# Conditioned residual maps: a ring of eight two-sample slots with 2 MB DMAs, and one 1,024-column eviction on each of two engines a sample

**Profile.** One profiled execution on the slowest core, in us unless ns is written; L12 is line 12 of the kernel. 1 busy time (PEld: TensorE's weight loads), 2 busy tenths in 40 slices (PEclk: granted clock), 3 DMA queues, 4 the chain that ended last, 5 costly groups with the idle time before them and its releaser, 6 DMA issues.

```text
span 650.0 us, 7005 instructions
## 1 busy us (share of the span) xinstructions
PE 502.8 (77%) x1280; PEld 233.2 (36%) x1280; DVE 229.4 (35%) x384; ACT 196.3 (30%) x272; POOL 128.1 (20%) x391
## 2 busy tenths in 40 slices
PE   1998978877887778778778787887788778877882
PEld 1444433333333333333333333333333333333330
DVE  0444333333333333333333333333333333333331
ACT  0343332322323232232322323223232232322321
POOL 2222122112211211121112111211221122111200
PEclk9999999999999999999999999999999999999997
DMA  8999999999999999999999999999999999999994
GB/s 358 410 426 425 427 427 427 427 427 427 427 427 427 428 427 427 427 428 427 427 427 428 427 427 427 427 427 427 427 428 427 427 427 427 427 427 427 420 413 175
DMA packets 37303, 271.67 MB, mean 418 GB/s; under 512 B 4273, under 2 KB 4274, under 8 KB 4274
## 3 DMA queue, kind: packets, MB, share of 16 engines
q1 hardware_dynamic: 18720, 137.37, 50.3%
q10 hardware_dynamic: 18578, 134.24, 49.0%
HBM read 137.38 MB, written 134.22 MB: 418 GB/s over the span
## 4 chain that ended last, share of the span: by engine, by line
DMA 82%; PE 13%; ACT 2%; issue 1%; ACTq 0%; POOLq 0%; SPq 0%; POOL 0%
DMA out_dram<-xt 55%; DMA xt<-in_x_dram 25%; PE bank L151 13%; ACT xt L212 2%; DMA bias_sb<-in_bias_dram 1%; PE comb L142 0%; SPq L96 0%; ACTq L216 0%; POOLq L113 0%; POOL map L119 0%; ACTq L215 0%; ACTq L203 0%; POOLq L115 0%; POOL map0T L117 0%; POOLq L119 0%
## 5 line engine op out<-in xcount | busy, mean ns | idle before, releaser
L151 PE MATMUL bank<-xt,both 128*128 128x512 f32 x1024 | 475.5, 607 | 122.9 <-DMA xt<-in_x_dram 122.9
L192 DVE TENSOR_SCALAR xt<-bank,bias_b 128x512 f32<-128x512 f32 x256 | 192.1, 750 | 352.7 <-PE bank L151 334.3
L151 PEld LDWEIGHTS bank<-xt,both 128*128 128x128 f32 x1024 | 185.5, 191 | 331.1 <-issue 195.2
L212 ACT ACTIVATE xt<-bank,bias_b 128x512 f32<-128x512 f32 x256 | 175.8, 687 | 414.3 <-PE bank L151 390.0
L117 POOL TENSOR_TENSOR map0T<-w0T_sb,ident 128x128 f32<-128x128 f32 x128 | 58.2, 455 | 493.5 <-issue 486.5
L142 PEld LDWEIGHTS comb<-map,map0T 128*128 128x128 f32 x256 | 48.9, 192 | 73.9 <-issue 60.3
L142 PE MATMUL comb<-map,map0T 128*128 128x128 f32 x256 | 49.9, 277 | 13.4 <-POOL map L119 13.4
L119 POOL TENSOR_TENSOR map<-w_sb,ident 128x128 f32<-128x128 f32 x128 | 58.3, 455 | 0.0
L176 DVE COPY both<-comb 128x128 f32<-128x128 f32 x128 | 37.3, 292 | 56.9 <-PE comb L142 56.9
L212 ACT ACT_TABLE_LOAD x16 | 20.5, 1283 | 29.2 <-issue 15.9
L121 POOL COPY bias_b<-bias_sb 128x1 f32 x128 | 23.8, 186 | 0.0
## 6 DMA issues: line engine op xcount, KB each, us to landing
xt<-in_x_dram SPq DMA_DIRECT2D x128, 1024.0 KB, 11.1
out_dram<-xt ACTq DMA_DIRECT2D x128, 1024.0 KB, 23.9
w_sb<-in_w_dram SPq DMA_DIRECT2D x1, 2048.0 KB, 9.5
w0T_sb<-in_w0T_dram SPq DMA_DIRECT2D x1, 1024.0 KB, 5.0
cond_sb<-in_conds_dram ACTq DMA_DIRECT2D x1, 1.0 KB
bias_sb<-in_bias_dram ACTq DMA_DIRECT2D x1, 16.0 KB, 9.6
```

Source lines behind the costliest of these rows:

```text
L151: nc.tensor.matmul(bank[j][:, :], both[:, s % PAIR, :], xt[:, s, j * CHUNK:(j + 1) * CHUNK], start=True, stop=True).then_inc(product_done, 1)
L192: nc.vector.tensor_scalar(xt[:, s, j * CHUNK:(j + 1) * CHUNK], bank[j][:, :], bias_b[:, s:s + 1], None, ALU.add).then_inc(result_ready[j], 1)
L212: nc.scalar.activation(xt[:, s, j * CHUNK:(j + 1) * CHUNK], bank[j][:, :], ACT.Identity, bias=bias_b[:, s:s + 1]).then_inc(result_ready[j], 1)
```

**Old kernel.**

| what | before |
|---|---|
| median time | 648.49 us |
| span of the profiled execution | 650.0 us |
| that execution's own time | not listed beside its span; the timed runs are 648.29 to 649.25 us |
| TensorE matmul, busy | 502.8 us (77%) |
| VectorE, busy | 229.4 us (35%) |
| ScalarE, busy | 196.3 us (30%) |
| GpSimd, busy | 128.1 us (20%) |
| bytes moved by DMA | 271.67 MB, mean 418 GB/s |
| DMA packets | 37,303, of them 4,273 under 512 B |

**Computes.**

```python
def cond0(x, weights, condition):
    W = weights[condition]
    return jnp.einsum('bct,bcd->bdt', x, W)

def cond1(x, subjects, weights, biases):
    w = weights[subjects]
    b = biases[subjects]
    out = jnp.einsum('bct,bcd->bdt', x, w)
    return out + jnp.transpose(b, (0, 2, 1))

x = x + cond0(x, L0_cond_weights, itok_B_0_15)
x = x + cond1(x, itok_B_0_31, L1_cond_weights, L1_cond_biases)
```

**Modification.** A slot now holds one sample of a ring of sixteen, and loads and stores move two neighbouring slots (2 MB) in one DMA. The semaphores that tell of loads and stores are one to a pair. The four one-bank PSUM tiles become two of 1,024 columns, `left` and `right`, each filled by two matmuls. VectorE evicts `left` and ScalarE evicts `right`, each in one instruction. The store of a pair is issued after the second sample's evictions.

```diff
@@ -27,13 +21,15 @@
     B, C, T = x.shape
     S0, S1 = w0T.shape[1], w1.shape[1]
     CHUNK = 512
-    NCH = T // CHUNK
-    SLOTS = 8
-    PAIR = 2
+    HALF = T // 2
+    SLOTS = 16
+    TURNS = B // SLOTS
     LOAD = 16
-    x_rows = x.rearrange("b c t -> (b c) t")
-    out_rows = out.rearrange("b c t -> (b c) t")
+    PAIRS = SLOTS // 2
+    x_pairs = x.rearrange("(q two) c t -> c q two t", two=2)
+    out_pairs = out.rearrange("(q two) c t -> c q two t", two=2)
     ctx = ExitStack()
     with ctx:
@@ -52,13 +48,14 @@
         bias_sb = sb("bias_sb", [C, S1])
         bias_b = sb("bias_b", [C, SLOTS])
         ident = sb("ident", [C, C])
-        map0T = sb("map0T", [C, PAIR, C])
-        map1 = sb("map1", [C, PAIR, C])
-        both = sb("both", [C, PAIR, C])
+        map0T = sb("map0T", [C, 2, C])
+        map1 = sb("map1", [C, 2, C])
+        both = sb("both", [C, 2, C])
         xt = sb("xt", [C, SLOTS, T])
-        bank = [pb(f"bank{j}", [C, CHUNK]) for j in range(NCH)]
-        comb = [pb(f"comb{j}", [C, CHUNK]) for j in range(PAIR)]
+        left = pb("left", [C, HALF])
+        right = pb("right", [C, HALF])
+        comb = [pb(f"comb{j}", [C, CHUNK]) for j in range(2)]
         cond_loaded = sem("cond_loaded")
         w0_loaded = sem("w0_loaded")
@@ -71,30 +68,29 @@
         bias_ready = sem("bias_ready")
         combined = sem("combined")
         both_ready = sem("both_ready")
-        product_done = sem("product_done")
-        result_ready = [sem(f"result_ready{j}") for j in range(NCH)]
-        x_loaded = [sem(f"x_loaded{s}") for s in range(SLOTS)]
-        stored = [sem(f"stored{s}") for s in range(SLOTS)]
+        left_done = sem("left_done")
+        right_done = sem("right_done")
+        left_out = sem("left_out")
+        right_out = sem("right_out")
+        x_loaded = [sem(f"x_loaded{q}") for q in range(PAIRS)]
+        stored = [sem(f"stored{q}") for q in range(PAIRS)]
         def starts(b):
             return isinstance(b, int) and b == 0
         block = ctx.enter_context(nc.Block())
         @block.sync
         def _(sp):
             sp.dma_start(w0T_sb[:, :, :], w0T).then_inc(w0_loaded, LOAD)
             sp.dma_start(w1_sb[:, :, :], w1).then_inc(w1_loaded, LOAD)
-            for s in range(SLOTS):
-                sp.dma_start(xt[:, s, :], x_rows[s * C:(s + 1) * C, :]).then_inc(x_loaded[s], LOAD)
-            with sp.Fori(1, B // SLOTS) as turn:
-                for s in range(SLOTS):
-                    sp.wait_ge(stored[s], turn * LOAD)
-                    sp.dma_start(xt[:, s, :], x_rows[bass.ds(turn * (SLOTS * C) + s * C, C), :]).then_inc(x_loaded[s], LOAD)
+            for q in range(PAIRS):
+                sp.dma_start(xt[:, 2 * q:2 * q + 2, :], x_pairs[:, q, :, :]).then_inc(x_loaded[q], LOAD)
+            with sp.Fori(1, TURNS) as turn:
+                for q in range(PAIRS):
+                    sp.wait_ge(stored[q], turn * LOAD)
+                    sp.dma_start(xt[:, 2 * q:2 * q + 2, :],
+                                 x_pairs[:, bass.ds(turn * PAIRS + q, 1), :, :]).then_inc(x_loaded[q], LOAD)
         @block.gpsimd
         def _(pool):
@@ -109,30 +105,26 @@
             pool.wait_ge(w1_loaded, LOAD)
             def pick(b, s):
-                p = s % PAIR
                 i0 = nc.values_load(cond_sb[0:1, 0, bass.ds(b, 1)], engines=[mybir.EngineType.Pool], min_val=0, max_val=S0 - 1,
                                     skip_runtime_bounds_check_because="conditions index the maps")
                 i1 = nc.values_load(cond_sb[0:1, 1, bass.ds(b, 1)], engines=[mybir.EngineType.Pool], min_val=0, max_val=S1 - 1,
                                     skip_runtime_bounds_check_because="conditions index the maps")
-                nc.gpsimd.tensor_tensor(map0T[:, p, :], w0T_sb[:, bass.ds(i0, 1), :], ident[:, :],
+                nc.gpsimd.tensor_tensor(map0T[:, s % 2, :], w0T_sb[:, bass.ds(i0, 1), :], ident[:, :],
                                         ALU.add).then_inc(map0_ready, 1)
-                nc.gpsimd.tensor_tensor(map1[:, p, :], w1_sb[:, bass.ds(i1, 1), :], ident[:, :],
+                nc.gpsimd.tensor_tensor(map1[:, s % 2, :], w1_sb[:, bass.ds(i1, 1), :], ident[:, :],
                                         ALU.add).then_inc(map1_ready, 1)
                 nc.gpsimd.tensor_copy(bias_b[:, s:s + 1], bias_sb[:, bass.ds(i1, 1)]).then_inc(bias_ready, 1)
             for s in range(SLOTS):
-                if s >= PAIR:
-                    pool.wait_ge(combined, s + 1 - PAIR)
+                if s >= 2:
+                    pool.wait_ge(combined, s - 1)
                 pick(s, s)
-            with pool.Fori(1, B // SLOTS) as turn:
-                first = turn * SLOTS
-                for s in range(SLOTS):
-                    pool.wait_ge(combined, first + (s + 1 - PAIR))
+            with pool.Fori(1, TURNS) as turn:
+                first = turn * SLOTS
+                for s in range(SLOTS):
+                    pool.wait_ge(combined, first + (s - 1))
                     pick(first + s, s)
         @block.tensor
         def _(pe):
@@ -143,13 +135,19 @@
                                  start=True, stop=True).then_inc(combined, 1)
             def product(b, s, turn):
-                pe.wait_ge(x_loaded[s], (turn + 1) * LOAD)
+                if s % 2 == 0:
+                    pe.wait_ge(x_loaded[s // 2], (turn + 1) * LOAD)
                 pe.wait_ge(both_ready, b + 1)
-                for j in range(NCH):
-                    if not starts(b):
-                        pe.wait_ge(result_ready[j], b)
-                    nc.tensor.matmul(bank[j][:, :], both[:, s % PAIR, :], xt[:, s, j * CHUNK:(j + 1) * CHUNK],
-                                     start=True, stop=True).then_inc(product_done, 1)
+                if not starts(b):
+                    pe.wait_ge(left_out, b)
+                nc.tensor.matmul(left[:, 0:CHUNK], both[:, s % 2, :], xt[:, s, 0:CHUNK], start=True, stop=True)
+                nc.tensor.matmul(left[:, CHUNK:HALF], both[:, s % 2, :], xt[:, s, CHUNK:HALF],
+                                 start=True, stop=True).then_inc(left_done, 1)
+                if not starts(b):
+                    pe.wait_ge(right_out, b)
+                nc.tensor.matmul(right[:, 0:CHUNK], both[:, s % 2, :], xt[:, s, HALF:HALF + CHUNK], start=True, stop=True)
+                nc.tensor.matmul(right[:, CHUNK:HALF], both[:, s % 2, :], xt[:, s, HALF + CHUNK:T],
+                                 start=True, stop=True).then_inc(right_done, 1)
             combine(0, 0)
@@ -160,14 +158,13 @@
                         if not starts(first + s):
                             pe.wait_ge(both_ready, first + s)
-                        combine(first + s + 1, (s + 1) % PAIR)
+                        combine(first + s + 1, (s + 1) % 2)
                     product(first + s, s, turn)
             group(0, False)
-            with pe.Fori(1, B // SLOTS - 1) as turn:
+            with pe.Fori(1, TURNS - 1) as turn:
                 group(turn, False)
-            group(B // SLOTS - 1, True)
+            group(TURNS - 1, True)
         @block.vector
         def _(dve):
@@ -184,38 +181,37 @@
                     if not (last and s == SLOTS - 1):
                         if not starts(b):
-                            dve.wait_ge(product_done, b * NCH)
-                        copy_map(b + 1, (s + 1) % PAIR)
+                            dve.wait_ge(right_done, b)
+                        copy_map(b + 1, (s + 1) % 2)
                     dve.wait_ge(bias_ready, b + 1)
-                    for j in range(0, NCH, 2):
-                        dve.wait_ge(product_done, b * NCH + (j + 1))
-                        nc.vector.tensor_scalar(xt[:, s, j * CHUNK:(j + 1) * CHUNK], bank[j][:, :],
-                                                bias_b[:, s:s + 1], None, ALU.add).then_inc(result_ready[j], 1)
+                    dve.wait_ge(left_done, b + 1)
+                    nc.vector.tensor_scalar(xt[:, s, 0:HALF], left[:, :], bias_b[:, s:s + 1], None,
+                                            ALU.add).then_inc(left_out, 1)
             group(0, False)
-            with dve.Fori(1, B // SLOTS - 1) as turn:
+            with dve.Fori(1, TURNS - 1) as turn:
                 group(turn, False)
-            group(B // SLOTS - 1, True)
+            group(TURNS - 1, True)
         @block.scalar
         def _(act):
             act.dma_start(cond_sb[:, :, :], conds).then_inc(cond_loaded, LOAD)
             act.dma_start(bias_sb[:, :], bias1).then_inc(bias_loaded, LOAD)
-            with act.Fori(0, B // SLOTS) as turn:
+            with act.Fori(0, TURNS) as turn:
                 first = turn * SLOTS
                 for s in range(SLOTS):
                     b = first + s
                     act.wait_ge(bias_ready, b + 1)
-                    for j in range(1, NCH, 2):
-                        act.wait_ge(product_done, b * NCH + (j + 1))
```

(17 more changed lines are left out.)

**Predicted.** The prediction took the DMA engines to bound the kernel and summed 648.5 - 1.3 (fewer small packets) - 0.6 (the early dip) to 646.6 us, with a range of 641.5 to 650.5.

**Effect.** New time over old: 0.9956, so close to no change.

| what | before | after |
|---|---|---|
| median time | 651.09 us (648.29 to 651.72, 20 runs) | 646.83 us (646.38 to 648.71, 20 runs) |
| ratio to before | | 0.9956, 95% interval 0.9946 to 0.9966 |
| span of the profiled execution | 650.0 us | 645.2 us |
| that execution's own time | not listed beside its span | 646.94 us |
| mean DMA rate | 418 GB/s | 421 GB/s |

The kernel became faster by 0.44%, or 2.9 us: (1 - 0.9956) x 650. The times of the kernel before scatter over 3.4 us, the wider part of the comparison, which is why the ratio with its interval is used here and not the difference of two medians. In the listed runs of before the time is 1.7 to 1.8 us above the span, so the profiled execution of before, with its span of 650.0 us, lies near 651.7 us, at the upper end of its kernel's times; that of after (646.94 us) lies in the middle of its own.

What follows compares the result with a forecast made beforehand.

Steps and rivals of the forecast that it cites:

- DMA bounds the kernel: Steady part: DMA engines have busy share 1.00 at 427 GB/s, with TensorE busy 78.58 of 100 us.
- Faster or fewer evictions buy nothing: PSUM evictions: making them faster or fewer gains no time, since TensorE itself waits for loads.
- Fewer completion packets: Half the DMAs: about 2,048 packets under 512 B go, 128 per engine, at an assumed 10 ns: 1.3 us, possibly nothing.
- The dip at 20 to 30 us: Early DMA rate dip to 400 GB/s: sixteen sample slots keep loads queued through it, gaining 0.6 us.
- The end is covered by queued stores: After the last load: some 8.7 us of computing two samples hidden by nearly 12 us of queued stores, no loss.
- The way to the other side: At the end: fewer stores queued, DMA idles while the last pair is computed, adding up to 4 us, about 651 us.

**Why the prediction was right in its time and wrong in part of its reasons.**

The forecast was 646.6 us, with 641.5 to 650.5 as its range; the kernel took 646.83 us, against 651.09 in the same comparison, a ratio of 0.9956 (0.9946 to 0.9966). The main cause of the gain is that the one DMA engine of sixteen that finishes last lost less time: it signalled the end of its part of a store (its landing) every 4.954 us a sample after the change and every 4.988 before, 4.4 us over 128 samples, in two traces whose spans differ by 4.8 us. (The trace of before is of one of its longest executions, near 651.7 us; by the timed ratio the gain is 2.9 us.) What lets it lose less is, as far as the runs show, that the core does less beside moving the data: with the evictions merged and nothing else changed the kernel took 647.70 us (ratio 0.9964), and with 2 MB DMAs and sixteen slots but four evictions a sample it took 647.52 us (ratio 0.9957), while a ring of sixteen 1 MB slots alone changed nothing (0.9998).

The time was met in part by luck. The forecast started from 648.5 us, where the same kernel had a median of 651.09 in the comparison, and it took off 1.9 us, where the ratio gives 2.9.

**DMA bounds the kernel.** Right. The share stays at 1.01 in the steady stretch, TensorE's idle time ends with loads, and 61 us less eviction time did not shorten anything directly. But the bound is not the sum of sixteen engines. Before ended with 5 us at a DMA share of 0.05, one engine of sixteen working alone, and so did after. Between 160 and 560 us, 793 of the 20,853 packets of 8 KB of before took more than the 309 ns of all others, and no two of them started within 300 ns of each other: they are one engine's, and with 0.087 us a sample they account for its distance to the others (4.988 against 4.906 us). When it works alone at the end its packets start 306 ns apart, as fast as those of the others. So it is delayed while the kernel computes, and not slow as such.

**Faster or fewer evictions buy nothing.** This step failed. I argued from the path: TensorE waits for loads, so an eviction's length is off it. No trace contradicts that for the length, but two of four evictions and four of thirteen semaphore signals a sample went with it, and the kernel with the merged evictions alone was 0.36% faster (interval 0.21% to 0.5%). In its trace the last DMA engine keeps 4.956 us a sample and the others 4.906, and 584 packets are lengthened instead of 793. Eight memsets a sample added on GpSimd to that kernel, in a tile that nothing reads, took the gain away again: 650.09 us, ratio 1.0000. Work off the path had its price on the path after all.

**Fewer completion packets.** I assumed 10 ns each, 128 fewer on each engine, 1.3 us. In the traces such a packet takes 9 ns, and where the last engine works alone the next packet starts 6 ns after it, so 0.8 us; the pace of the engines that are not behind confirms it, 4.906 us a sample with two DMAs and 4.900 with one. The Trainium skill, "DMA: Bandwidth & Descriptors", section "Anatomy of one DMA — SWDGE (gpsimd) path", says of the semaphore write on this chip that its bubble is tiny, about one cycle. It says so of DMAs issued by GpSimd; here, with DMAs issued by SyncE and ScalarE, the trace agrees that it is small, at 6 ns beside the 306 from one 8 KB packet to the next. So the mechanism was right and the term somewhat too large. For the last engine the halved DMA count with its waits and register work is worth more than that, since 2 MB DMAs in sixteen slots brought 0.43% (2.8 us) without the merged evictions; the runs don't divide that between the packets and the instructions of issuing.

**The dip at 20 to 30 us.** I expected 0.6 us. The dip only moved: in before 378 GB/s in 20 to 25 us and 421 in 25 to 30, and after it 419 and 416 GB/s in 20 to 30 us and 406 in 30 to 40, a loss against 427 GB/s of 0.6 us before and 0.7 after. A ring of sixteen 1 MB slots alone kept its dip (390 GB/s in 20 to 30 us) and its time (ratio 0.9998). The term was worth nothing.

**The end is covered by queued stores.** Right. From the landing of the last load to the last store's issue it took 8.67 us (I had 8.7), and the last engine did not run dry: it ended its last five stores 4.9 us apart, the last at 644.7. The way to the other side was real: with only four slots of two samples the DMA share fell to 0.51 while the last pair was computed, and the kernel took 653.67 us, ratio 1.0052. Of the kernels run, only this one with its shallow ring got there.

So 1.9 us were forecast from two terms, of which 0.8 and none were found. The other 2.1 of the measured 2.9 us came from a cause that was not in the sum. The Trainium skill, "DMA: Bandwidth & Descriptors", section "Latency and other measured facts", says that two of the sixteen DMA engines, 7 and 15, are usually slower than the rest in traces. The trace agrees in that one engine is behind, by 16.1 us at sample 112; it does not name the engine. The Trainium skill's best guess for the cause, which it calls not certain, is contention over the descriptor rings of DMAs that GpSimd issues. That can't be what happens here, since every DMA that this kernel issues is issued by SyncE or ScalarE, and one engine is behind all the same.

**What stays open.** By what way a compute engine's instruction lengthens the packets of one DMA engine was not shown. It is not the loading of code: the traces list 5 packets of that kind before, 9 after and 6 with the memsets. Nor is it ScalarE's table loads, which fell from 16 to 8 with sixteen slots alone as well, without a gain. Every timed run was recorded by the profiler, so I can't say whether it is the instructions or the recording of them that takes that engine's time; a run that is not recorded would tell. Nor was a price for a signal separated from that for an instruction: the kernels with four evictions and few signals (0.9977) and with two and more signals (0.9972) agree within their intervals. And why the two halves of the change don't add up (0.9964 and 0.9957 alone, 0.9956 together) is not explained; the last engine's distance to the first was 0.050 and 0.060 us a sample with either and 0.054 with both, as if some 0.05 us of it had another source, but with one trace each that is a guess.

**What to carry to other kernels.**

Where DMA is busy throughout, look at the last five microseconds and at the pace of the first and the last landing of each transfer, not at the mean rate: if one engine works alone at the end, its losses set the time, and the mean hides them. In this kernel work off the path was not quite free: merging evictions, or halving the DMAs in a deep ring, brought some 0.4% each, and no more together. Before a pace is compared between two traces, see where each traced execution lies in the scatter of its kernel; here that alone could be 0.027 us a sample. Larger DMAs needed a ring deep enough that stores still queue while the last large slot is computed: with half the slots the same kernel lost 0.5% instead of gaining 0.4%.

**What the runs showed of the hardware.**

- One of sixteen DMA engines was behind in every trace that was not starved: 4.954 to 4.998 us a sample against 4.90 to 4.91 of the others. Its 8 KB packets were lengthened from 309 ns to a median 315 while the kernel computed (793 of them in 400 us before, 584 with merged evictions), and started 306 ns apart when it worked alone.
- 1,024 memsets of 98 ns on a GpSimd that is idle for 80% of the span, unrelated to any transfer, cost the kernel 2.4 us (650.09 against 647.70) in runs that the profiler recorded.
- DMAs of 64 partitions instead of 128, with the same 8 KB packets, ran at 220 GB/s while only loads ran, where those of 128 ran at 424 (median packet 629 ns against 309), and at 377 in the middle (427 before); the kernel took 718.41 us.
- With pairs of samples, TensorE stood still up to 2.6 us ahead of a pair, and its granted clock fell to 0.5 (1.2 GHz) at times: the mean was 0.957, against 0.992 before and 0.996 with 1 MB DMAs and merged evictions. Its busy time rose from 502.8 to 511.0 us, which cost nothing, since it waited for loads. The waits of TensorE in the kernel after (engine, line, what it waited for: us, times, longest) and in the kernel before:

```profile
PE left L143 <- DMA xt<-in_x_dram: 102.7, 56, 2.6
```

```profile
PE bank L151 <- DMA xt<-in_x_dram: 122.9, 115, 2.0
```
